# Group sums in four PSUM banks, reordered slots and a final stage in 128-column steps, in a four-layer graph network

**Profile.** How to read it: one execution, slowest core, us unless ns; L and a number is a source line. 1 busy time by engine, 2 the same in 40 slices (tenths; PEclk the granted TensorE clock), 3 DMA queues, 4 the chain that set the end, 5 groups by cost and what they waited for, 6 DMA issues and landing times. The chain is left out here.

```text
span 7016.7 us, 136722 instructions
## 1 busy us (share of the span) xinstructions
PE 4646.0 (66%) x23129; PEld 3330.3 (47%) x23130; DVE 3438.0 (49%) x11290; ACT 3077.5 (44%) x6571; POOL 3202.5 (46%) x3244
## 2 busy tenths in 40 slices
PE   4556666466656776566549999967766256666667
PEld 1133333355445555454437777645554134444444
DVE  7864444333216765566533333235554234545556
ACT  7933333244335554354433333335444134545447
POOL 0025444345545556455652334533455555555551
PEclk9878787699878998777769999988898577877778
DMA  2212222133333444465544444436665344445444
GB/s 75 75 46 71 64 67 68 46 106 105 100 90 120 145 140 128 132 190 180 170 130 127 131 136 135 133 113 197 190 195 175 114 122 140 146 138 147 139 141 144
DMA packets 1061001, 879.24 MB, mean 125 GB/s; under 512 B 134328, under 2 KB 866000, under 8 KB 1060924
## 3 DMA queue, kind: packets, MB, share of 16 engines
q1 hardware_dynamic: 960572, 697.60, 32.6%
q0 software_dynamic: 100352, 180.83, 10.0%
HBM read 491.13 MB, written 412.40 MB: 129 GB/s over the span
## 5 line engine op out<-in xcount | busy, mean ns | idle before, releaser
L564 POOL DMA_INDIRECT M<-table_a,six x1176 | 1205.1, 1025 | 1032.4 <-PE banks L965 618.0
L965 PE MATMUL banks<-M,OH 128*128 x9408 | 1441.2, 314 | 338.8 <-issue 240.8
L965 PEld LDWEIGHTS banks<-M,OH 128*128 128x128 f32 x9408 | 1352.5, 225 | 533.3 <-issue 510.0
L564 POOL DMA_INDIRECT M<-table_b,six x784 | 779.6, 994 | 886.1 <-PE banks L965 616.1
L653 ACT ACTIVATE AG<-banks x1176 | 633.3, 590 | 1250.3 <-remote 768.0
L1311 DVE TENSOR_TENSOR OH<-lane,dstrel 128x1024 f32<-128x1024 f32 x588 | 720.3, 1226 | 733.6 <-remote 312.2
L956 PE MATMUL banks<-zero_h 128*128 128x512 f16 x1176 | 405.9, 431 | 753.2 <-ACT AG L653 395.5
L559 POOL DMA_INDIRECT edges_by_block<-pack,pos_i x392 | 376.1, 959 | 817.0 <-DVE pos_i L1184 697.5
L653 ACT ACTIVATE T<-banks 128x512 f32<-128x512 f32 (+1 forms) x588 | 297.0, 522 | 908.6 <-DMA table_b<-T 318.2
L564 POOL DMA_INDIRECT M<-table_pairs,six x392 | 407.8, 1040 | 470.6 <-DVE ES L1395 342.8
L883 PE MATMUL banks<-ident,HO 128*128 128x128 f32 x2352 | 416.2, 306 | 243.2 <-issue 105.6
(11 more groups left out here) (270 smaller groups left out, 8000.3 us busy)
## 6 DMA issues: line engine op xcount, KB each, us to landing
XB<-state SPq DMA_DIRECT2D x392, 256.0 KB
state<-T SPq DMA_DIRECT2D x196, 256.0 KB
table_a<-T SPq DMA_DIRECT2D x784, 64.0 KB
state<-Z SPq DMA_DIRECT2D x196, 256.0 KB
h_turned<-HT SPq DMA_DIRECT2D x196, 256.0 KB
table_pairs<-T SPq DMA_DIRECT2D x392, 128.0 KB
M<-messages SPq DMA_DIRECT2D x98, 512.0 KB
XB<-in_x SPq DMA_DIRECT2D x390, 128.0 KB
```

The lines of the kernel that those rows point to most:

```text
L564: nc.gpsimd.indirect_dma_start(out=M[:, slot, :], out_offset=None, in_=table, in_offset=bass.IndirectOffsetOnAxis(ap=idx, axis=0)).then_in ...
L965: last = mm(banks[:, ds(sums_at[k], P)], OH[:, b * US + k, :], source[:, ds(rows_at[k], P)], start=False, stop=False, skip_group_check=True)
```

**Old kernel.**

| | before |
|---|---|
| time, median of 3 | 6974.96 us (6971.34 to 7012.22) |
| profiled execution | 7018.52 us, span 7016.7 us |
| TensorE matmul busy | 4646.0 us (66%) |
| VectorE busy | 3438.0 us (49%) |
| ScalarE busy | 3077.5 us (44%) |
| GpSimd busy | 3202.5 us (46%) |
| mean granted TensorE clock | 0.835 |

**Reference program.**

```python
edge_index = jnp.stack([src, dst])
h = jnp.maximum(_layernorm(x), 0.0); x = x + L0(h, src, dst, W1, b1, W2, b2)   # two degree-normed convolutions
h = jnp.maximum(_layernorm(x), 0.0); x = x + L1(h, W, b, src, dst)             # [h, mean of neighbours] @ W.T + b
h = jnp.maximum(_layernorm(x), 0.0); x = x + L2(h, src, dst, ...)              # two mean convolutions, 128 -> 256 -> 128
h = jnp.maximum(_layernorm(x), 0.0); x = x + L3(h, edge_index, edge_weight, ...)
# each: msgs = jnp.take(h, src); agg = segment_sum(msgs, dst, num_segments=50000)
# L3: messages = gelu([h[src], h[dst], edge_weight] @ We1 + be1) @ We2 + be2, summed by dst,
#     then u = gelu([h, sum] @ Wu1 + bu1) @ Wu2 + bu2 and layernorm(h + u, gamma, beta)
```

**Modification.** PSUM banks 0 to 3 now hold group sums in turn (three before). A window is cut into two halves of four steps; each half has its own bank to copy out and its own bank to zero, and `walk` waits for the copy of two windows before at its start and for the first copy of the window before at its middle. The other products move to banks 4 to 6, and bank 7 holds the row of lane numbers and three biases as PSUM operands for VectorE. In walks 2, 3 and 5 VectorE's work for a group is cut into parts (`walked`) whose links wait for a part further back. In the last stage ScalarE's norming pass is gone: VectorE applies mean, scale, gamma and beta in steps of 128 columns, and ScalarE takes over the copy of the sums into `T1`. The copy of x in rank order moves from the first walk to the stage in which edges are ranked and placed.

```diff
 def walk(ph):
-    for k in range(3):
+    for k in range(2):
         mm(ps[k], zero_h[:, 0:P], zero_h[:, :], start=True, stop=False, skip_group_check=True)
...
-    need(pe, ev_act, w + WINS * ph)
-    if unused is not None:
-        unused(i, b)
-    for k in range(2):
-        mm(banks[:, ds(fresh_at[k], W4)], zero_h[:, 0:P], zero_h[:, :], start=True, stop=False, skip_group_check=True)
+    need(pe, ev_act, w + (WINS * ph - 1))
+    mm(banks[:, ds(fresh_at[0], W4)], zero_h[:, 0:P], zero_h[:, :], start=True, stop=False, skip_group_check=True)
...
     for k in range(US):
+        if k == US // 2:
+            need(pe, ev_first, w + WINS * ph)
+            mm(banks[:, ds(fresh_at[1], W4)], zero_h[:, 0:P], zero_h[:, :], start=True, stop=False, skip_group_check=True)
         last = mm(banks[:, ds(sums_at[k], P)], OH[:, b * US + k, :], source[:, ds(rows_at[k], P)],
                   start=False, stop=False, skip_group_check=True)
...
 def sums(ph):
...
-    need(act, s_pre, w + (at(ph + 1, "pre") - 2))
+    used = "var" if ph + 1 in (2, 3, 5) else "pre"
+    need(act, s_var if used == "var" else s_pre, w + (at(ph + 1, used) - 2))
     need(act, ev_act, w + WINS * ph)
     stand(act)
-    copy(AG[:, ds(spot[2], W4)], banks[:, ds(spot[0], W4)])
+    copy(AG[:, ds(spot[2], W4)], banks[:, ds(spot[0], W4)]).then_inc(ev_first, 1)
     copy(AG[:, ds(spot[3], W4)], banks[:, ds(spot[1], W4)]).then_inc(ev_act, 1)
...
-    lanes = lane[:, :].rearrange("p (o d) -> p o d", o=1).broadcast_to([P, US, P])
+    lanes = (lanes_p if ph in (0, 1, 2, 4) else lane[:, :]).rearrange("p (o d) -> p o d", o=1).broadcast_to([P, US, P])
...
+    parts = [(4, summed_rows), (0, onehots(d - 1)), (4, stats)] + ([(3, biased)] if bias is not None else [])
+    if extra is not None:
+        parts = [extra] + parts
+    return parts + [(5, roots), (4, variances), (5, offsets)]
...
-staggered(dve, [(0, onehots(1)), (4, coefficients(2, s_pre)), (6, added(2, ...)), (3, pre(2, ndr, b2bc))], chain, 4)
+staggered(dve, walked(2, ndr, b2_p, (7, added(2, ...))), chain, 4)
...
-staggered(act, [(5, product(2)), (4, turned(2)), (3, normed(2, None)), (0, sums(1)), (2, deviations(2, (s_pre, at(2, "pre"))))])
+staggered(act, [(3, deviations(2, (s_pre, at(2, "pre")))), (1, sums(1)), (4, normed(2, None)), (5, product(2)), (4, turned(2))])
...
 def updated(i, b):
     g = 2 * i + b
     dve.wait_ge(s_mm, g + (at(6, "mm") + 1))
-    need(dve, s_nrm, g - 1)
-    link(v.tensor_tensor(q(Z[:, b, :]), q(ps[5 + 2 * b]), four(bu2bc), ALU.add))
+    link(v.tensor_tensor(q(Z[:, b, :]), q(ps[6 + b]), four(bu2bc), ALU.add))
     spread(6, b, Z[:, b, :]).then_inc(s_var, 1)
 
 def final(i, b):
     g = 2 * i + b
+    dve.wait_ge(s_sd, g + (at(6, "sd") + 1))
+    v.reciprocal(SC[:, b, :], SD[:, b, :])
     dve.wait_ge(late[b], turns(6, "late", i) + 16)
-    link(v.tensor_tensor(q(XB[:, b, :]), q(XB[:, b, :]), four(bet), ALU.add))
-    dve.wait_ge(s_nrm, g + 1)
+    for j in range(Q4):
+        v.tensor_tensor(q(XB[:, b, :])[:, j, :], q(XB[:, b, :])[:, j, :], bet[:, :], ALU.add)
     need(dve, st[b], turns(6, "st", i))
-    link(v.tensor_tensor(q(T2[:, b, :]), q(HO[:, b, :]), four(gam), ALU.mult))
-    v.tensor_tensor(T2[:, b, :], T2[:, b, :], XB[:, b, :], ALU.add).then_inc(s_fin, 1)
+    stand(dve)
+    for j in range(Q4):
+        last = v.scalar_tensor_tensor(q(T2[:, b, :])[:, j, :], q(Z[:, b, :])[:, j, :], MV[:, b, j, 0:1], gam[:, :], ALU.subtract, ALU.mult)
+    link(last)
+    for j in range(Q4):
+        last = v.scalar_tensor_tensor(q(T2[:, b, :])[:, j, :], q(T2[:, b, :])[:, j, :], SC[:, b, j:j + 1], q(XB[:, b, :])[:, j, :], ALU.mult, ALU.add)
+    last.then_inc(s_fin, 1)
 
-staggered(dve, [(0, edges6), (L + 6, updated), (L - 1, onehots(5)), (L + 7, coefficients(6, s_z6)), (L + 2, pre6), (L + 8, final)], chain, 6)
+staggered(dve, [(0, edges6), (L + 6, updated), (L - 1, onehots(5)), (L + 7, final)], chain, 4)
...
-staggered(act, [(1, messages), (LEADE + 5, hidden6), (LEADE, sums(5)), (LEADE + 6, deviations(6, (s_z6, 0))), (LEADE + 3, turned(6)), (LEADE + 7, normed6)])
+staggered(act, [(1, messages), (LEADE + 5, hidden6), (LEADE + 2, copied6), (LEADE, sums(5)), (LEADE + 6, deviations(6, (s_fin, 0))), (LEADE + 3, turned(6))])
...
-staggered(sp, [(3, store0), (1, rows_for(s_ho))])
+staggered(sp, [(1, rows_for(s_ho)), (4, store0), (4, by_rank)])
```

More of the change, by code:

```diff
@@ L72, in over, with mark @@
         self.i = None
-    def link(self, ins):
+    def mark(self, ins):
         ins.then_inc(self.sem, 1)
@@ L77, in link, with made, after @@
             self.done += 1
[L78 to L81, removed]
+            return self.done
+        self.k += 1
+        return self.i, self.per, self.done - self.first * self.per + self.k
+    def made(self, less):
+        if self.i is None:
+            return self.done - less
+        return self.i, self.per, self.done - self.first * self.per + self.k - less
+    def after(self, mark):
+        if not isinstance(mark, int):
+            mark = mark[0] * mark[1] + mark[2]
+        self.eng.wait_ge(self.sem, mark)
+    def link(self, ins):
+        self.after(self.mark(ins))
 def staggered(eng, parts, chain=None, links=0):
@@ L224, in program @@
         ps = [banks[:, k * W4:(k + 1) * W4] for k in range(8)]
-        pt = ps[3]
+        pt = ps[4]
+        lanes_p, b1_p, b2_p, lb_p = (ps[7][:, k * P:(k + 1) * P] for k in range(4))
         s_clamp = sem("degrees_clamped"); s_pow = sem("roots_made"); s_norm = sem("norms_made"); s_sb = sem("sign_biases_made"); s_sg = sem("signs_made"); s_df = sem("steps_differenced"); s_const = sem("consts_made"); s_cv = sem("consts_cast"); s_load = sem("edges_loaded")
@@ L298, in half_of @@
             if d == 4:
-                return [ps[4 + 2 * h].rearrange("p (j k d) -> p j k d", j=2, k=2)[:, :, k, :] for h in range(2)]
-            return [banks[:, (4 + 2 * b) * W4:(6 + 2 * b) * W4].rearrange("p (j k d) -> p j k d", j=Q4, k=2)[:, :, k, :]]
+                return [ps[7 - 3 * h].rearrange("p (j k d) -> p j k d", j=2, k=2)[:, :, k, :] for h in range(2)]
+            return [banks[:, 5 * W4:7 * W4].rearrange("p (j k d) -> p j k d", j=Q4, k=2)[:, :, k, :]]
         def parts_of(d, t):
@@ L379, in _, with by_rank @@
             sp.dma_start(deg_row.rearrange("(k c) p -> c k p", k=Q4), q(dgT[:, :])).then_inc(s_dr, 16)
-            staggered(sp, [(3, store0), (1, rows_for(s_ho))])
+            def by_rank(i, b):
+                g = 2 * i + b
+                for j, r in enumerate(spots(g)):
+                    if isinstance(g, int) and g == GROUPS - 1 and j >= 2:
+                        part = slice((j - 2) * (REST // 2), (j - 1) * (REST // 2))
+                        sp.dma_start(q(x_rank[g])[part, 2, :], rest(2)[part]).then_inc(sx[b], 16)
+                        continue
+                    r = nc.s_assert_within(r, 0, (FULL - 1) * P, skip_runtime_bounds_check_because="the last two ranks are the last two blocks")
+                    sp.dma_start(q(x_rank[g])[:, j, :], a["x"][ds(r, P), :]).then_inc(sx[b], 16)
+            staggered(sp, [(1, rows_for(s_ho)), (4, store0), (4, by_rank)])
             for k in range(2):
@@ L425, in kept @@
                     sp.wait_ge(sems[k], turns(d + 1, what))
[L427 to L443, removed]
+            staggered(sp, [(5, placed(1, tabs[1], T1, (s_t1, "t1"), st))])
+            for k in range(2):
+                sp.wait_ge(sx[k], 64 * TURNS)
             def load2(i, b):
@@ L699, in do @@
                     stand(act)
-                    copy(HT[:, b, :], pt).then_inc(s_ht, 1)
+                    copy(HT[:, b, :], ps[3] if d == 0 else pt).then_inc(s_ht, 1)
                 return do
@@ L779, in hidden6, with copied6 @@
                 stand(act)
-                nc.scalar.activation(H[:, b, 1, :], ps[4], ACT.Gelu, bias=bu1col[:, 0:1]).then_inc(s_hid, 1)
-            def normed6(i, b):
+                nc.scalar.activation(H[:, b, 1, :], ps[5], ACT.Gelu, bias=bu1col[:, 0:1]).then_inc(s_hid, 1)
+            def copied6(i, b):
                 g = 2 * i + b
-                act.wait_ge(s_z6, g + 1)
-                need(act, s_fin, g - 1)
+                full_ = min(g + 2, WINS) if isinstance(g, int) else g + 2
+                act.wait_ge(ev_act, full_ + WINS * 5)
+                need(act, s_tr, g + (at(6, "tr") - 1))
                 stand(act)
[L787 to L790, removed]
+                copy(T1[:, b, :], held(i, b)).then_inc(s_pre, 1)
             settled(act, 5)
-            staggered(act, [(1, messages), (LEADE + 5, hidden6), (LEADE, sums(5)), (LEADE + 6, deviations(6, (s_z6, 0))), (LEADE + 3, turned(6)), (LEADE + 7, normed6)])
+            staggered(act, [(1, messages), (LEADE + 5, hidden6), (LEADE + 2, copied6), (LEADE, sums(5)), (LEADE + 6, deviations(6, (s_fin, 0))), (LEADE + 3, turned(6))])
         @block.tensor
@@ L881, in do @@
                     need(pe, s_ht, g + at(d, "ht"))
+                    if d == 4:
```

(94 more changed lines are left out.)

157 lines of the change are left out of this document (61 added, 96 removed).

**After the run.** Run time went up by 7.7%.

The kernel became slower: 7542.04 us (median of 10 runs, 7500.25 to 7577.36) against 7004.44 us in the same comparison. The ratio is 1.0775, 95% interval 1.0744 to 1.0805. The prediction was 6450 us, faster.

The account below looks back on a forecast made before the run. Hand-offs between in-order queues were taken to bound five of six walks, TensorE the fourth. From 6975 us, 290 (fourth bank) and 280 (sixth walk) came off and 45 was added: 6450 us, range 6180 to 6780.

Parts of the forecast that it names:

- longer fills of the loops: A cost term in the sum for the whole kernel: filling the loops takes longer, put at +25 us.
- With the fourth bank the wait for the copy comes off the path: Walks 1, 2, 3 and 5: TensorE's wait for ScalarE's copy goes; three quarters of 395.5 us won, about 290 us.
- The way to the other side: New waits of 1 us a turn over five walks, sixth walk gains little: 7150 us; slower given 0.07.
- The fourth walk is full on TensorE, nothing changes there.: Walk 4: TensorE is busy 200 of 200 us and loses no work, so no gain was counted.
- The sixth walk falls by 280 us: Walk 6: a turn falls from 14.3 to 11.8 us, over 98 groups and some 14 turns of filling.
- The loop through ScalarE's norming: Walk 6: norming, `updated`, one-hots, window, copies, norming is cut; VectorE stood 6.2 us a turn at `updated`.
- The smaller terms: Costs added to the sum: moving x to the placing stage +20 us, filling the loops +25 us.

**Why the prediction was wrong.**

**The main cause, and the step that failed most.** The new order of the slots in walks 2 to 5 made the kernel slower. The prediction put it at nothing: its sum had 25 us for longer fills of the loops and no other term for it. It cost some 480 us. With the old parts and their order put back there (the row buffers of two walks and one wait of ScalarE go with them), and the four sum banks, the operands in PSUM, the moved copy of x and the new final stage all kept, the kernel took 7062 instead of 7542 us, 1.0092 instead of 1.0775 times before, and walks 2, 4 and 5 took 788, 1014 and 928 us instead of 955, 1174 and 1057. Most of it is one part: VectorE's addition at the head of its turn, which waits for ScalarE's copy of the same group. In walks 2 and 5 ScalarE makes that copy late in its own turn, behind the norming, which needs the offsets that VectorE makes last. So each engine's turn waits for the other's, 9.04 us from copy to copy in walk 2. With the addition alone moved behind the row products and the one-hots, walks 2 and 5 lost 122 and 58 us; with it moved to the end of the turn in walk 4, that walk lost 159 us. Together that is 339 of the 513 us between the two profiles.

**"With the fourth bank the wait for the copy comes off the path": the second step that failed.** The prediction read 395.5 us of TensorE's idle time, ended by the copy of the window before, as time to be won in walks 1, 2, 3 and 5, and took three quarters of it, 290 us. That number counts all six walks; by the trace 10.7 and 84.7 us of it lie in walks 4 and 6. More than that, it was a place where TensorE stood, not what set the pace. With the old slots and four banks it fell to 154.8 + 30.7 us, and walks 2, 3 and 5 took 788, 794 and 928 us against 775, 754 and 919 us before. Only walk 1, whose slots were not reordered, became shorter, from 805 to 702 us, and there the wait for the copy fell by just 21 us (63.3 to 42.0), while ScalarE's wait for stores into the table fell by 318 us when the copy of x left that walk. That points to the moved copy of x; no run tells the two apart. "Perfetto Trace Analysis" in the Trainium skill, Optimizing Tensor Performance, advises rotating matmul groups through PSUM banks so that copying one overlaps the next. No walk here shows a gain that is surely the fourth bank's.

**The way to the other side was named, and priced too low.** The prediction gave 7150 us, with a chance of 0.07 for any slower outcome, to new waits of 1 us a turn, from row sums ahead of VectorE's one-hots and from a bank that two products share in the fourth walk. New waits in each turn were right, and larger: turns grew by 2.6 us in walk 2, 1.7 in walk 4 and 1.7 in walk 5. Their places were others. It was the addition at the head of VectorE's turn, which the prediction did not name, and the shared bank cost little: with the addition moved and that bank kept, walk 4 took 1015 us against 1022 before, and TensorE stood 6.3 us in 700 before the transposes. Fewer banks in walks 2 and 5 did no harm either: in the kernel before, with one pair of product banks in place of two, they took 789 and 926 us. So the cause that "Perfetto Trace Analysis" in the Trainium skill, Optimization Strategy, gives for a gap that repeats, too little room in SBUF or PSUM, was not the one here; the gap repeats in every turn and order makes it.

**"The fourth walk is full on TensorE, nothing changes there."** A full engine is not safe from a new wait. TensorE fell from 200.00 to 172.72 of 200 us, and the turn rose from 9.54 to 11.25 us, since its transposes came to wait for row products behind the addition. With the addition moved behind the row products the turn was 9.54 us again. But in the kernel before, VectorE's new order alone cost nothing (9.54 us), though VectorE stood 485.6 of 700 us at the addition. So more of the new walk 4 belongs to the ring. By the code that is TensorE's own new order, with the output products last in its turn; no run shows it by itself.

**"The sixth walk falls by 280 us": it rose by 37, the third step that failed.** The loop through ScalarE's norming was read from one line with 6.2 us of idle time in each turn, of which ScalarE's norming ended the smaller part (33.6 of 173.1 us) and "remote", which names no engine, most (125.5 us). With the norming gone, VectorE's idle time there was 179.9 us in 400 us. What does set the turn of walk 6 was not tried and stays open.

**The smaller terms.** The stage into which the copy of x moved grew by 51 us, put at 20. Walk 3, with neither product copy nor addition, grew by 58 us, and by 40 us in the run with the old slots; putting ScalarE's sums ahead of the deviations did not change it. That one is not explained. In all the forecast missed by 1092 us: some 480 are the order, some 250 the bank (290 promised; with the old slots walks 1, 2, 3 and 5 together were 40 us shorter than before), and 317 the sixth walk.

**What to carry to other kernels.**

Before reordering slots in queues that run in order, write down for each turn what its first part waits for and what the last part of the other engine's turn waits for; if the two close into a ring, the turns add up instead of overlapping, and no busy share shows it. A part that waits for another engine belongs behind those that others wait for, or at a lag of its own. Look at the whole ring, though, and not at one slot: in walk 4 the same part at the head of the turn left the turn at 9.54 us among the other queues' old orders, and went with 11.25 us among the new ones. Idle time that a wait ends is worth something only if nothing else ends a moment later, so a wait that is taken away should be priced by what comes next in that turn.

**What was not expected.**

The edit that moved a copy to the head of ScalarE's turn in walk 5 cost 360 us, more than any other single edit, because the buffer it writes still had to be stored: 554.9 us of waits for that DMA in 1000 us. And in walk 6 TensorE stands within its windows with nothing in the profile to wait for. Stretches of over 1 us from the start of one of a window's matmuls to the start of the next, where no zeroing stands between them, add up to 222 us in the kernel after and 147 us in the kernel before, against 0 to 61 us in every other walk of the two. Their cause is open.
